# Half of a graph attention kernel's adjacency loads on GpSimd's queue instead of SyncE's

## Chip, cores and metric

The kernel runs on one core of a Trainium2 chip. The metric is the device time of one execution in microseconds. The kernel before is given by the median of three runs, and its profile is a further execution.

## What is computed

The reference is one graph attention layer on 4096 nodes with 128 features, with a residual. Cut to what matters:

```python
h = jnp.maximum(_layernorm(x), 0.0)                    # x: 4096 x 128 f32
H = h @ W_w.T + W_b
e = (H @ a_src)[:, None] + (H @ a_dst)[None, :] + a_b  # 4096 x 4096
e = jnp.where(adj == 0, -jnp.inf, e)                   # adj: 4096 x 4096 int32
e = jnp.where(e >= 0, e, 0.2 * e)
out = x + jax.nn.softmax(e, axis=1) @ H
```

The adjacency is 64 MB of int32 and is read once.

## The kernel before

The exponential of a leaky sum is split into products of row factors and column factors: on each side of the sign of s + t the weight of an edge is a product. So the large matrix is needed only as two 0/1 masks (an edge with a positive sum, an edge with a negative one), and TensorE multiplies the masks by tables `BD` that hold H times the column factors in a high and a low part.

The work runs in C = 8 supersteps of 512 output rows, each of 8 steps of 512 columns. The adjacency of a superstep comes as 8 half tiles `raw` (128 x 2 x 1024 int32, 1 MB), in a ring of RING = 4. One half tile is four transfers of 256 KB, one for each column quarter: quarter q goes to partitions 32q to 32q + 31 (`load`, L229 to L232). All are issued by SyncE (SP). A slot is loaded again when ScalarE has converted it to bytes (`bytes_of`, L361 to L367, which counts `raw_converted`; each transfer adds 16 to `raw_in` of its slot, four transfers are FILL). VectorE turns the bytes by transposes into `AT` (`turn`, L453, counted in `halves_turned`).

The loads run one superstep ahead: in step r of superstep m ScalarE converts half tile 8m + r + 8. Step 0 of a superstep needs all eight of its halves turned.

A step on the engines: ScalarE writes one or two sign planes into `lo_mask` (`signs_of`, L327) and VectorE the other three or two (L571, so 20 in a superstep); VectorE makes the masks from `AT` and the signs (L579, L582); TensorE does 32 matmuls (L911, L913) into eight PSUM banks. At r = EVICT = 9 (step 1 of the superstep after) ScalarE and VectorE take the sums out (L379, L635). At r = DIVIDE = 6 of the next superstep VectorE divides (`divide`, L660 to L669), GpSimd adds the residual in four instructions (L822), and SP stores four 64 KB tiles (`store`, L246 to L250).

SP's program order in the steady stage is: four stores of superstep m, each behind a wait on `res_ready`, then the eight half tiles from AHEAD = 26 on (`loads`, L252 to L256), each behind a wait on `raw_converted`. Its first twelve half tiles go out before that (L235 to L238), without a store between.

GpSimd normalises part of x, and in superstep 0 it makes the tables with VectorE and ScalarE: for each c `low_B(c)` (L793), a wait for `D_ready`, and `product(c + 2)` (L785), since `prod` has three buffers. ScalarE's `tables_hi(c)` (L357) and VectorE's `tables_lo(c)` (L621) stand between. VectorE's masks of step c wait for `B_ready` of c, that is for `low_B(c)`. After that GpSimd has the residual adds alone (L818 to L824).

## Time and profile before

| | |
|---|---|
| median of three runs | 355.05 us (354.21 to 357.53) |
| the profiled execution | 356.57 us, its span 354.7 us |
| mean granted TensorE clock in it | 0.968 |
| PE / DVE / ACT / POOL busy in the span | 76% / 80% / 64% / 16% |
| HBM read / written | 69.34 MB / 2.10 MB |
| share of the queue of DMA packets, as a share of 16 engines' span | 83.5% |
| 256 loads of the adjacency, 256 KB each: median from issue to landing | 10.8 us |

The span is the time from the first to the last instruction of the profiled execution. PE is TensorE, DVE VectorE, ACT ScalarE, POOL GpSimd, SP SyncE. Busy shares are means over stages with different limits; an instruction that only issues a transfer is not counted as busy.

### The profile page before, as it was taken

To read this page: it belongs to the slowest core of one execution; us is meant where nothing else is said; L and a number is where in the kernel's file an instruction comes from. 1 tells how busy PE (TensorE), PEld (TensorE's weight loads), DVE (VectorE), ACT (ScalarE), POOL (GpSimd) and SP (SyncE) were. 2 spreads that over 40 slices of the span, in tenths; PEclk is the share of its full clock that TensorE was granted. 3 is DMA by queue.
4 is the path that set the end of the run, shared out by engine and by line. 5 is a ranking of instruction groups with operands and counts; after the bars stand their busy time and mean duration, and the time that the engine had idled before them with its cause. 6 is when DMAs were issued, how large, how long until landed. Compare 5 with 4: busy or idle time off the path is not lost.

```text
span 354.7 us, 6906 instructions
## 1 busy us (share of the span) xinstructions
PE 270.4 (76%) x2230; PEld 224.6 (63%) x2230; DVE 282.2 (80%) x613; ACT 226.1 (64%) x227; POOL 57.0 (16%) x67
## 2 busy tenths in 40 slices
PE   0817978665999897887968795879785878789992
PEld 0805836454877776666757684668574767678881
DVE  3787789999999896779677975799479867799924
ACT  3163889977488784668666756667666746765201
POOL 0062029876000200020000100020002000200202
PEclk9965998899999999999999999999999999999998
DMA  6999999996939989998999989998999799700001
GB/s 199 242 243 244 230 255 261 277 280 165 229 85 244 245 211 243 242 240 198 248 241 237 229 218 238 239 237 201 242 239 239 196 240 238 176 19 1 18 12 31
DMA packets 26142, 71.60 MB, mean 202 GB/s; under 512 B 4496, under 2 KB 8720, under 8 KB 26128
## 3 DMA queue, kind: packets, MB, share of 16 engines
q1 hardware_dynamic: 26128, 71.46, 83.5%
q14 instruction: 10, 0.08, 0.1%
q8 instruction: 4, 0.07, 0.1%
HBM read 69.34 MB, written 2.10 MB: 201 GB/s over the span
## 4 chain that ended last, share of the span: by engine, by line
DMA 23%; SPq 17%; PE 14%; issue 8%; DVE 7%; ACT 5%; POOL 1%; ACTq 0%; POOLq 0%; DVEq 0%
DMA raw<-in_adj 23%; SPq L232 13%; PE ps L911 7%; PE ps L913 7%; SPq L250 4%; ACT lo_mask L327 3%; ACT adj L366 2%; DVE lo_mask L579 2%; DVE attn L667 1%; POOL res L822 1%; DVE tot L660 1%; DVE hi_mask L582 1%; DVE lo_mask L571 1%; DVE acc L684 0%; DVE AT L453 0%
## 5 line engine op out<-in xcount | busy, mean ns | idle before, releaser
L911 PE MATMUL ps<-BD,hi_mask 128*128 128x258 f16 x1024 | 232.5, 273 | 54.2 <-DVE hi_mask L582 49.8
L913 PE MATMUL ps<-BD,lo_mask 128*128 128x258 f16 x1024 | 232.6, 275 | 0.0
L911 PEld LDWEIGHTS ps<-BD,hi_mask 128*128 128x128 fp8e4 x1024 | 100.7, 98 | 77.7 <-issue 63.9
L366 ACT ACTIVATE adj<-raw 128x2048 fp8e4<-128x2048 int32 x56 | 106.5, 1906 | 61.1 <-DMA raw<-in_adj 61.1
L913 PEld LDWEIGHTS ps<-BD,lo_mask 128*128 128x128 fp8e4 x1024 | 100.1, 98 | 14.9
L571 DVE TENSOR_SCALAR lo_mask<-s_bc,nt_col 128x512 uint8<-128x512 f32 (+1 forms) x160 | 84.2, 591 | 0.0
L327 ACT ACTIVATE lo_mask<-s_bc,H 128x512 int8 (+1 forms) x96 | 76.8, 854 | 9.9 <-PE ps L913 9.9
L453 DVE STREAM_TRANSPOSE AT<-adj 128x256 uint32<-128x256 uint32 x128 | 48.8, 419 | 32.0 <-ACT adj L366 31.8
L822 POOL TENSOR_TENSOR res<-attn,x_sb 128x128 f32<-128x128 f32 x32 | 17.4, 568 | 246.9 <-DVE attn L667 232.9
L579 DVE SCALAR_TENSOR_TENSOR lo_mask<-AT,lo_mask 128x512 uint32<-128x512 uint32 x64 | 44.5, 695 | 10.2 <-ACT lo_mask L327 8.9
L582 DVE SCALAR_TENSOR_TENSOR hi_mask<-AT,lo_mask 128x512 uint32<-128x512 uint32 x64 | 48.1, 751 | 2.2
L379 ACT ACTIVATE ga<-ps,AC_col 128x258 f32<-128x258 f32 x32 | 14.0, 468 | 20.3 <-PE ps L913 20.1
L785 POOL TENSOR_TENSOR xn<-H,BD_col 128x516 f32<-128x516 f32 x15 | 20.6, 1396 | 26.9 <-ACT BD_col L336 22.1
L295 ACT ACTIVATE adj<-raw 128x2048 fp8e4<-128x2048 int32 x7 | 13.4, 1908 | 14.0 <-DMA raw<-in_adj 14.0
L859 PE MATMUL ps<-small,xn 128*128 128x128 f32 x32 | 6.3, 332 | 9.9 <-DVE xn L536 9.9
L635 DVE SCALAR_TENSOR_TENSOR acc<-ps,AC_col,ga 128x258 f32<-128x258 f32 x28 | 11.9, 476 | 0.8 <-ACT ga L379 0.7
L846 PE MATMUL ps<-AT,w_src_bc 128*128 128x512 f32 x16 | 10.6, 773 | 1.8 <-ACT s_bc L308 1.7
L859 PEld LDWEIGHTS ps<-small,xn 128*128 128x128 f32 x32 | 4.7, 172 | 10.5 <-DVE xn L536 10.5
L793 POOL TENSOR_TENSOR BD<-xn,BD 128x516 f16<-128x516 f32 x8 | 11.0, 1380 | 0.0
L357 ACT ACTIVATE BD<-xn 128x1032 f16<-128x1032 f32 x7 | 7.5, 1067 | 5.4 <-POOL xn L785 5.2
L465 DVE BATCH_NORM_STATS2 stats<-x_sb 128x6 f32<-128x128 f32 x32 | 6.9, 278 | 5.0 <-DMA x_sb<-in_x 5.0
L871 PEld LDWEIGHTS ps<-w_aug,AT 128*128 128x128 f32 x64 | 8.8, 209 | 2.9 <-issue 2.1
(94 smaller groups left out, 115.4 us busy)
## 6 DMA issues: line engine op xcount, KB each, us to landing
raw<-in_adj SPq DMA_DIRECT2D x256, 256.0 KB, 10.8
x_sb<-in_x SPq DMA_DIRECT2D x16, 128.0 KB, 3.0
out<-res SPq DMA_DIRECT2D x32, 64.0 KB
small<-in_weights SPq DMA_DIRECT2D x1, 132.5 KB, 2.3
```

The lines of the kernel that those rows point to most:

```text
L232: sp.dma_start(raw[B * q:B * q + B, h % RING], adj_q[c, k, pair, q]).then_inc(raw_in[h % RING], 16)
L250: sp.dma_start(out_rows[m, k], res[:, k, :]).then_inc(res_stored[k], 16)
L327: last = nc.scalar.activation(signs[:, k], s_bc[:, bass.ds(ss * 512, 512)], ACT.Sign, bias=H[:, K * c + k, T_:T_ + 1])
L366: nc.scalar.activation(adj8[:, r % RING, :], raw[:, r % RING].rearrange("p s j -> p (s j)"), ACT.Sign, saturate=False).then_inc(raw_conver ...
L453: last = V.transpose(at_v[:, parity, r // 2, 2 * (r % 2) + i], adj8[:, r % RING, 1024 * i:1024 * i + 1024].bitcast(u32) .rearrange("p (c b ...
L571: last = V.tensor_scalar(signs[:, k], s_bc[:, bass.ds(ss * 512, 512)], nt_col[:, K * c + k:K * c + k + 1], ONE8, ALU.is_lt, ALU.mult)
L579: V.scalar_tensor_tensor(out=lo_mask[:, r % RING], in0=adjT, scalar=EDGE, in1=lo_mask[:, r % RING], op0=ALU.bitwise_and, op1=ALU.bitwise_a ...
L582: V.scalar_tensor_tensor(out=hi_mask[:, r % RING], in0=adjT, scalar=EDGE, in1=lo_mask[:, r % RING], op0=ALU.bitwise_and, op1=ALU.bitwise_x ...
L785: last = nc.gpsimd.tensor_tensor(prod[:, c % PRODS, part], H[:, K * c:K * c + K, 0:PAD], BD_col[:, part, K * c:K * c + K].unsqueeze(2).to_ ...
L822: nc.gpsimd.tensor_tensor(res[:, k, :], attn[:, k, :], x_sb[:, bass.ds(4 * m + k, 1), :].rearrange("p o f -> p (o f)"), ALU.add).then_inc( ...
L911: T.matmul(ps[:, g, 0:2 * PAD], his[:, k, P * g:P * g + P], tables[:, K * c + k, 0], start=first, stop=final)
L913: last = T.matmul(ps[:, 4 + g, 0:2 * PAD], los[:, k, P * g:P * g + P], tables[:, K * c + k, 1], start=first, stop=final)
```

## The change

The first twelve half tiles (FIRST = 8 + RING) stay with SP in all four quarters. From the thirteenth on SP issues quarters 0 and 1 and GpSimd quarters 2 and 3. GpSimd's transfers count on semaphores of their own, `raw_by_pool`, so `bytes_of` waits for half of the earlier amount on `raw_in` and for as much on `raw_by_pool`. GpSimd's program gets the loads in three places: one half tile behind each round of the table stage (c = 1 to 7), the rest up to AHEAD behind that stage, and eight half tiles behind the four residual adds of each superstep. The residual adds themselves stay as they are.

```diff
     QUADRANTS = (0, 2, 1, 3)
+    SP_PART, POOL_PART = (0, 1), (2, 3)
+    FIRST = 8 + RING
...
+        raw_by_pool = [sem(f"raw_by_pool{i}") for i in range(RING)]
...
-            def load(h, c, k, pair):
+            def load(h, c, k, pair, part):
 
-                for q in QUADRANTS:
+                for q in part:
                     sp.dma_start(raw[B * q:B * q + B, h % RING], adj_q[c, k, pair, q]).then_inc(raw_in[h % RING], 16)
...
-            for h in range(8 + RING):
+            for h in range(FIRST):
                 if h >= RING:
                     sp.wait_ge(*converted(h - RING))
-                load(h, h // 8, h % 8 // 2, h % 2)
+                load(h, h // 8, h % 8 // 2, h % 2, QUADRANTS)
...
                         sp.wait_ge(raw_converted, 8 * m + (r - RING))
-                        load(r, m + r // 8, r % 8 // 2, r % 2)
+                        load(r, m + r // 8, r % 8 // 2, r % 2, SP_PART)
 
-                loads(0, 8 + RING, AHEAD)
+                loads(0, FIRST, AHEAD)
...
-                def bytes_of(m, r):
+                def bytes_of(m, r, first=False):
 
-                    act.wait_ge(raw_in[r % RING], m * (2 * FILL) + (FILL * (r // RING) + 3 * FILL))
+                    if r < RING and first:
+                        act.wait_ge(raw_in[r % RING], 3 * FILL)
+                    else:
+                        act.wait_ge(raw_in[r % RING], m * FILL + (FILL // 2 * (r // RING) + 3 * FILL))
+                        act.wait_ge(raw_by_pool[r % RING], m * FILL + FILL // 2 * (r // RING))
                     act.wait_ge(halves_turned, 8 * m + (r + 5))
...
+                def loads(m, r0, r1):
+
+                    for r in range(r0, r1):
+                        pool.wait_ge(raw_converted, 8 * m + (r - RING))
+                        for q in POOL_PART:
+                            pool.dma_start(raw[B * q:B * q + B, r % RING],
+                                           adj_q[m + r // 8, r % 8 // 2, r % 2, q]).then_inc(raw_by_pool[r % RING], 16)
+
+                def residual(m):
+
                     for k in range(K):
                         pool.wait_ge(attn_ready, 4 * m + (k + 1))
...
+                pool.sem_inc(res_ready, 4)
+                product(2)
+                for c in range(1, C):
+                    low_B(c)
+                    if c + 2 < C:
+
+                        pool.wait_ge(B_ready, c)
+                        pool.wait_ge(D_ready, c)
+                        product(c + 2)
+                    loads(0, FIRST - 1 + c, FIRST + c)
+                loads(0, FIRST + C - 1, AHEAD)
+                with pool.Fori(0, FULL) as m:
+                    residual(m)
+                    loads(m, AHEAD, AHEAD + 8)
+                residual(FULL)
+                loads(FULL, AHEAD, 8 * (C - FULL))
+                for m in range(FULL + 1, C):
+                    residual(m)
```

## Rows read from the trace of the kernel before

**Rows 1.** The page: the span in 40 equal slices, DMA share in tenths, rate

```profile
DMA  6999999996939989998999989998999799700001
GB/s 199 242 243 244 230 255 261 277 280 165 229 85 244 245 211 243 242 240 198 248 241 237 229 218 238 239 237 201 242 239 239 196 240 238 176 19 1 18 12 31
```

**Rows 2.** Windows: length, each engine's busy time and instructions, clock, DMA share, rate

```profile
core 0: us, PE busy (x) PEld busy (x) DVE busy (x) ACT busy (x) POOL busy (x), PEclk, DMA share, GB/s
60.00:80.00 20.00, 14.06 (x109) 11.07 (x107) 19.90 (x24) 17.34 (x16) 16.67 (x13) 0.91 1.03 278
214.00:240.00 26.00, 18.29 (x159) 15.26 (x160) 20.88 (x44) 17.79 (x16) 2.23 (x4) 1.00 1.04 238
310.00:345.00 35.00, 32.99 (x295) 28.85 (x296) 28.19 (x56) 13.84 (x19) 2.23 (x4) 1.00 0.05 13
```

**Rows 3.** Waits: engine, line, what it waited for, us in total, times, longest

```profile
ACT adj L366 <- DMA raw<-in_adj: 61.1, 38, 3.5
PE ps L911 <- DVE hi_mask L582: 49.8, 27, 3.0
SPq L250 <- POOL res L822: 67.5, 17, 23.9
```

**Rows 4.** Windows around four stores, and the lowest rate at full share

```profile
240.00:244.00 4.00, 3.91 (x36) 3.17 (x33) 3.65 (x9) 3.94 (x7) 0.00 (x0) 1.00 0.56 133
244.00:246.00 2.00, 1.64 (x15) 1.47 (x16) 2.00 (x5) 1.88 (x2) 0.00 (x0) 1.00 1.02 278
258.00:260.00 2.00, 0.65 (x7) 0.59 (x7) 1.97 (x5) 1.32 (x1) 0.00 (x0) 1.00 1.00 231
```

**Rows 5.** VectorE's division, 110 to 310 us: ns min/median/max, first and last start

```profile
L660 DVE TENSOR_TENSOR tot<-acc x6: 686/690/690, 118.6 to 305.8; 128x516 f32<-128x516 f32 x6
```

**Rows 6.** VectorE: L582 from 88 to 119 us, then its timeline (start, us)

```profile
L582 DVE SCALAR_TENSOR_TENSOR hi_mask<-AT,lo_mask x9: 691/692/692, 88.0 to 118.0; 128x512 uint32<-128x512 uint32 x9
...
88.65 1.30 DVE L571 TENSOR_SCALAR lo_mask<-s_bc,nt_col 128x512 uint8<-128x512 f32 x3
...
118.60 0.69 DVE L660 TENSOR_TENSOR tot<-acc 128x516 f32<-128x516 f32 x1
...
120.89 1.91 DVE L571 TENSOR_SCALAR lo_mask<-s_bc,nt_col 128x512 uint8 x3
```

**Rows 7.** SyncE's issues: all loads by line, then chain of waits after a store

```profile
L232 SPq DMA_DIRECT2D raw<-in_adj x256: 311/317/5106, 8.7 to 295.4; - x128
DMA to landing us min/median/max: 3.4/10.8/14.7
...
237.43 5.11 SPq L232
...
242.71 0.32 SPq L232
...
243.21 0.32 SPq L232
```

**Rows 8.** GpSimd: adds and products by line, then its timeline [idle before <-releaser]

```profile
L822 POOL TENSOR_TENSOR res<-attn,x_sb x16: 499/602/639, 157.2 to 271.0; 128x128 f32<-128x128 f32 x16
L785 POOL TENSOR_TENSOR xn<-H,BD_col x10: 1228/1428/1495, 60.3 to 82.8; 128x516 f32<-128x516 f32 x10
...
67.17 1.31 POOL L793 TENSOR_TENSOR BD<-xn,BD 128x516 f16<-128x516 f32 x1
69.52 2.82 POOL L785 TENSOR_TENSOR xn<-H,BD_col 128x516 f32<-128x516 f32 x2 [1.04 <-DVE BD L621]
...
75.30 2.82 POOL L785 TENSOR_TENSOR xn<-H,BD_col 128x516 f32<-128x516 f32 x2 [1.68 <-DVE BD L621]
...
81.48 2.82 POOL L785 TENSOR_TENSOR xn<-H,BD_col 128x516 f32<-128x516 f32 x2 [2.08 <-DVE BD L621]
...
231.96 2.23 POOL L822 TENSOR_TENSOR res<-attn,x_sb 128x128 f32<-128x128 f32 x4 [35.29 <-DVE attn L667]
```

**Rows 9.** VectorE's sign operation: 88 to 119, 232 to 234.5, 76 to 86 us

```profile
L571 DVE TENSOR_SCALAR lo_mask<-s_bc,nt_col x20: 480/509/524, 88.7 to 115.0; 128x512 uint8<-128x512 f32 x13, 128x512 uint8 x7
L571 DVE TENSOR_SCALAR lo_mask<-s_bc,nt_col x3: 696/701/707, 232.6 to 233.8; 128x512 uint8 x3
L571 DVE TENSOR_SCALAR lo_mask<-s_bc,nt_col x5: 503/1299/1381, 77.1 to 84.5; 128x512 uint8<-128x512 f32 x5
```

**Rows 10.** Timeline of one step: a conversion, VectorE's masks of step 3, its next signs

```profile
69.30 0.68 DVE L579 SCALAR_TENSOR_TENSOR lo_mask<-AT,lo_mask 128x512 uint32<-128x512 uint32 x1
...
212.38 1.91 ACT L366 ACTIVATE adj<-raw 128x2048 fp8e4<-128x2048 int32 x1 [3.51 <-DMA raw<-in_adj]
216.49 0.91 DVE L571 TENSOR_SCALAR lo_mask<-s_bc,nt_col 128x512 uint8 x2
```

More of the change, by code:

```diff
@@ L385, in step @@
                     if turn and r != EVICT:
-                        bytes_of(m, r - lag)
+                        bytes_of(m, r - lag, first=build and r - lag < RING)
                     act.wait_ge(steps_used, 8 * m + (r + 1))
```

17 lines of the change are left out of this document (8 added, 9 removed).

## The prediction

> **What bounds the kernel now.** I read four views in this order. First the page's slices [rows 1]: the DMA row shows how much of the time the 16 DMA engines work, and the reader sees nines nearly without break until slice 35 of 40, then nearly nothing. So the loads of the adjacency set the time until about 310 us, and what follows is a tail without loads. Second, the windows [rows 2]: between 214 and 240 us the DMA engines are full and carry 238 GB/s, while VectorE works 20.88 of 26 us and TensorE 18.29 of 26. In the tail (310 to 345 us) TensorE works 32.99 of 35 us. The middle is bound by the transfer, the tail by TensorE. Third, the waits [rows 3]: ScalarE's conversions wait 61.1 us for `raw`, TensorE 49.8 us for the masks that come of them, and SyncE's queue sits 67.5 us on its store waits. Fourth, small windows around one block of four stores [rows 4]: from 240 to 244 us, when those stores pass, the rate falls to 133 GB/s and is back at 278 right after.
>
> The period follows from VectorE's division, which runs once for each superstep: six of them from 118.6 to 305.8 us, so (305.8 - 118.6) / 5 = 37.44 us [rows 5]. The sum agrees: one superstep loads 8 half tiles of 4 x 256 KB = 8.389 MB, which takes 35.2 us at 238 GB/s, and the stores' stretch loses 4 us x (238 - 133) / 238 = 1.8 us. That makes 37.0 us.
>
> What would the period be if loads did not bind it? Between 88.0 and 118.0 us the loads are not the limit (VectorE works nearly without a break) and no GpSimd instruction runs: nine L582 there mean eight steps in 29.95 us, and the division with what follows takes 120.89 - 118.60 = 2.29 us more [rows 6]. So the compute floor is 32.24 us, 5.2 us under the period.
>
> **The change, part by part.**
>
> *SyncE issues half as many loads in the steady stage.* One issue is 0.32 us, and in the burst after a store the issues stand 0.50 us apart [rows 7]. SP issues 16 fewer for each superstep, 8.0 us of its queue. This is off the path: SP waits 67.5 us in total for the adds [rows 3] and a transfer lands 10.8 us after its issue (median), with about three half tiles queued ahead of it in the DMA engines. That queue hides the issues, so I count nothing; without it, the burst of 8.0 us would lie bare and halving it would be worth up to 8 us a superstep.
>
> *GpSimd issues the other 16, 8 half tiles x 2.* The trace of before has no transfer issued from GpSimd, so its price is bounded: below by SP's 0.32 us, above by GpSimd's long products, 1.43 us (median), plus the 0.18 us that SP spends between issues (0.50 - 0.32), so 1.61 us. I take the row of the shortest GpSimd instruction, the residual add, 0.60 us, plus 0.18 us: 0.78 us an issue, 1.57 us a half tile [rows 8]. For a superstep that is 12.5 us (5 to 26 us) beside 2.2 us of adds. GpSimd stands idle for the rest of 37.44 us, so its queue is no bound until an issue costs (37.44 - 2.2) / 16 = 2.2 us.
>
> *Order on GpSimd.* Its loads stand behind the four adds of the superstep, as SP's stood behind the four stores. At 231.9 us the adds begin, they end at 234.2 us; SP's first load after the stores began at 237.43 us and took 5.11 us to issue [rows 7, 8]. So GpSimd's half of that tile leaves about 3 us before SP's did and can fill part of the stores' stretch. The bounds are none and all of the 1.8 us; I take half, 0.9 us.
>
> *Two queues instead of one.* What rate the DMA engines reach when two queues feed them the two halves of the partitions, the trace does not show directly. It shows that 238 GB/s is no ceiling: the same transfers ran at 278 GB/s from 60 to 80 us [rows 2] and again for 2 us after the stores [rows 4]. Bounds: 231 GB/s (the lowest window at full share) and 278 GB/s. I take a rate of at least 255 GB/s, about midway, since a second queue has other packets to offer when the first one's are held up. At that rate the loads need 32.9 + 0.9 = 33.8 us for a superstep.
>
> *VectorE beside a busy GpSimd.* This speaks against the change. VectorE's sign operation L571 takes 0.51 us with GpSimd idle (20 of them from 88.7 to 115.0 us), 0.70 us beside the short adds, and 1.30 us (median) beside the long products [rows 9]. The surcharge is 0.19 or 0.79 us; the lower bound is nothing, since a queue's issue need not touch what L571 needs. An issue is nearest to the short adds, so I charge each of the 16 issues one sign operation delayed by 0.19 us: 3.1 us. While loads bind, the cover is better: a conversion ends at 214.29 us and releases the slot, and VectorE then does transposes and masks until the next signs at 216.49 us [rows 10], 2.2 us in which both issues (1.57 us) fit. Where VectorE binds, that order is lost, hence the full charge. Period: 32.24 + 3.1 = 35.36 us, above the loads' 33.8 us, so VectorE's chain becomes the bound. For the loads 8.389 MB / (35.36 - 0.9) us = 243 GB/s would already do.
> The other way round, an issue could wait for VectorE: three signs in a row take 1.30 us [rows 6], so 0.78 + 1.30 = 2.1 us an issue and 16 x 2.1 + 2.2 = 35.8 us for a superstep, still under 37.44 us.
> The Trainium skill (SBUF — State Buffer, section "SBUF: two separate sides") has the rule behind that: a transfer issued from GpSimd has its descriptors written by GpSimd's cores, which are locked out while VectorE runs an operation in a two-port mode. The rows agree that signs and GpSimd hold each other up; that an issue is caught in it no run here shows. By the page's example, 3.1 us for an overlapped transfer, the estimate is 16 x 3.1 + 2.2 = 52 us for a superstep, and the time some 70 us longer.
>
> *The build stage.* From c = 1 on, each round of GpSimd's tables (L785, L793) gains one half tile's issues. Until 68.5 us GpSimd runs them back to back; the low parts that end there were needed by VectorE's masks at 69.30 us [rows 10], so 0.8 us is spare. Two rounds carry issues by then: 2 x 1.57 - 0.8 = 2.3 us late. The rounds after have GpSimd idle for 1.68 and 2.08 us [rows 8], which covers 1.57 us each. VectorE is full here [rows 2], and steps release loads, so 2.3 us passes to the end. Bounds: 0.5 us at 0.32 us an issue; at 1.61 us, 2 x 3.2 - 0.8 + (3.2 - 1.7) + (3.2 - 2.1) = 8.2 us.
>
> *Extra waits.* ScalarE waits on two counters for a half tile instead of one: the later part counts, and behind it stand ScalarE's signs and evictions, for which VectorE and TensorE wait. GpSimd waits for each conversion before its two issues; behind it stand the next adds, which SP's stores need, and VectorE's division only a superstep later, so some 35 us cover it. In the tail nothing changes: no load is left.
>
> **The sum.** Five periods shrink by 37.44 - 35.36 = 2.08 us: -10.4 us; the build stage gives +2.3 us. That is -8.1 us against the profiled execution's span of 354.7 us, so 346.6 us. Its own time was 356.57 us (1.9 us lie around the span) and the median of the runs 355.05 us; I put the difference on the median: 347.0 us.
>
> **Rivals.**
> *The rate stays at 238 GB/s.* All transfers run on the same 16 engines, full already [rows 2]; against it stand the 278 GB/s rows. Only the stores' stretch shrinks, by 0.9 us: 5 x 0.9 = 4.5 us saved, 2.3 lost: 352.9 us, between 346 and 363 us with the bounds of those terms.
> The Trainium skill (DMA: Bandwidth & Descriptors, section "Issuing engines are not separate DMA queues") has that rule: issuing from several engines saves only the time to issue. By it the sum ends at this rival's time; the full DMA share agrees with it, the 278 GB/s rows leave it open.
>
> *GpSimd and VectorE hold each other up (the other side).* Place: L571 in each step. It decides from a surcharge of (37.44 - 32.24) / 20 = 0.26 us on each of the 20 sign operations of a superstep, between the two measured ones. If half of them pay 0.79 us, the period is 40.1 us: +13.4 us, with the build stage 371 us; with the upper build term 377 us. For it: 1.30 us beside long products. Against it: the 2.2 us of cover.
>
> *Two queues slow each other.* For it: in the stores' stretch, where two kinds of packets share the engines, 133 GB/s pass. Against it: 278 GB/s right behind. At 231 GB/s with the store stretch as it is, 36.3 us instead of 35.2 us of loads: 5 x 1.1 + 2.3 us, 363 us; every further 10 GB/s below costs about 8 us, so 371 us at 221. It decides at a rate under 238 GB/s.
>
> That the change does nothing is no case: the code moves 16 of 32 load issues of each superstep.
>
> **Chances.** Forecast 0.46 (own range 329, with no surcharge and no build loss, to 353, with the upper build term); same rate 0.24; the collision of GpSimd and VectorE 0.20; slower rate 0.10. About 1% is what a measurement can tell from no change: 351.5 to 358.6 us. Faster: nearly all of the forecast (0.41) and less than half of the second (0.10), 0.51. Same: 0.05 + 0.12 + 0.04 + 0.01 = 0.22. Slower: 0.27, of which 0.16 are collision and 0.085 the slower rate. The range 331 to 367 us leaves out the best end of the forecast (0.04) and the upper halves of the last two (0.16).
>
> **What the changed profile would show.** Rate: 20 us windows between 120 and 300 us at 255 GB/s or more, with a DMA share that may fall under 1.0 as VectorE takes over; 238 GB/s there would make the second case. Price of an issue: GpSimd's queue rows, 0.78 us, and its idle time. Surcharge: the median of L571 in the steady stage, 0.70 us or less against 0.51. Period: the division's first and last start, 35.4 us apart. Build stage: the first division about 2.3 us after 118.6 us. The forecast is wrong if an issue costs over 2.2 us, if L571's mean surcharge passes 0.26 us, or if the rate does not rise.

## The result, and the profile after

The changed kernel is slower.

| | before | after |
|---|---|---|
| median (lowest to highest, runs) | 356.7 us (351.21 to 360.15, 10) | 370.0 us (366.9 to 373.09, 10) |
| ratio of after to before, 95% interval | | 1.0439 (1.0385 to 1.0493) |
| span of the profiled execution | 354.7 us | 367.1 us |

The forecast was 347.0 us with a range of 331 to 367 us, so both the direction and the range were missed. The span grew by 12.4 us. I find those 12.4 us first, going from the start of the span to its end, and then ask of each piece why.

VectorE's division marks the supersteps. Its group between 110 and 315 us of the changed kernel (ns min/median/max, first and last start):

```profile
L667 DVE TENSOR_TENSOR tot<-acc x6: 685/690/691, 126.1 to 312.4; 128x516 f32<-128x516 f32 x6
```

Against [rows 5] the first one is 126.1 - 118.6 = 7.5 us late. The five periods behind it are (312.4 - 126.1) / 5 = 37.25 us each instead of 37.44 us, which is 0.9 us off all five together, where the prediction had 10.4 us. The rest of the loss lies at the end. The line of the block's last instructions in the changed kernel (DRAIN is the instruction with which each engine closes its program: ns, start in us):

```profile
L82 POOLq DRAIN  x1: 9077/9077/9077, 357.8 to 357.8; - x1
L82 SPq DRAIN  x1: 13/13/13, 361.1 to 361.1; - x1
```

All engines are done by 361.1 us, and GpSimd's closing DRAIN lasts until 366.9 us. Before, it took 0.42 us from 350.8 us on, and SP's, from 354.4 us, was last. From the sixth division to the start of GpSimd's DRAIN it is 45.4 us (45.0 before), and from there to the end 9.3 us (3.9 before). So the sum is 7.5 - 0.9 + 0.4 + 5.4 = 12.4 us. There are three things to explain: a late start, periods that did not shrink, and a long end.

The windows that answer to [rows 2], of the changed kernel (length, busy time of each engine, granted clock, DMA share, GB/s):

```profile
60.00:80.00 20.00, 15.06 (x96) 11.29 (x96) 19.90 (x22) 16.28 (x15) 16.42 (x17) 0.74 0.99 223
214.00:240.00 26.00, 18.35 (x147) 15.07 (x145) 17.45 (x39) 15.30 (x14) 8.17 (x15) 0.87 0.99 231
310.00:345.00 35.00, 35.00 (x315) 30.57 (x314) 33.18 (x69) 18.13 (x23) 4.05 (x8) 1.00 0.11 27
```

The table stage loads at 223 GB/s instead of 278. The window from 214 to 240 us (231 instead of 238 GB/s) lies at another place of a superstep in the two kernels, so for the steady stage a longer one is better: 120 to 280 us, first of the changed kernel and then of the kernel before.

```profile
120.00:280.00 160.00, 133.23 (x1103) 111.42 (x1101) 125.11 (x271) 111.08 (x104) 49.88 (x89) 0.93 1.01 238
120.00:280.00 160.00, 126.80 (x1103) 105.89 (x1102) 125.65 (x270) 109.50 (x103) 11.13 (x20) 1.00 0.98 231
```

There the changed kernel carries 238 GB/s and the one before 231 GB/s, so the second queue adds no more than 3%. The waits of the changed kernel that answer to [rows 3] (engine, line, what it waited for, us in total, times, longest):

```profile
POOL raw L821 <- ACT adj L373: 132.6, 38, 12.6
ACT adj L373 <- DMA raw<-in_adj: 51.1, 24, 8.7
PE ps L937 <- DVE hi_mask L589: 46.4, 14, 8.2
```

ScalarE's conversions wait less in sum than before (51.1 against 61.1 us), but in fewer and longer pieces: the longest is 8.7 us, where it was 3.5 us. This shape is the first clue. The loads come in a burst, and then there is nothing for a long time.

Where such a gap comes from stands in the chain of waits. From the changed kernel (start, us, what):

```profile
201.88 0.62 SPq L253
202.75 0.54 SPq L253
...
203.60 10.09 SPq L235
213.87 8.70 DMA raw<-in_adj
...
227.17 0.60 ACT lo_mask L330
```

SP issues the stores of the superstep (L253 is the store), and its next load (L235) takes 10.09 us to issue instead of 0.32 us. The transfer issued next lands 8.70 us later, at 222.6 us. Behind the first five blocks of stores that load takes 2.56, 6.20, 10.09, 2.06 (here the fourth store took 7.21 us) and 11.31 us; before it was 3.40 to 5.11 us (the 5.11 us stand in [rows 7]). Counted from the start of the first store to the end of that load's issue, SP is held 6.1 to 14.2 us here and was held 9.2 to 10.3 us before. So a blocked SP queue is not new. New is that half of the loads no longer stands behind it.

Both kinds of stretch show in the DMA view, by queue (packets, MB, share of 16 engines; q1 is SP's queue, q0 GpSimd's). From 120 to 130 us, ahead of the first block of stores, and from 145 to 149 us, behind it, in the changed kernel:

```profile
DMA packets 883, 2.90 MB, mean 290 GB/s; under 512 B 174, under 2 KB 174, under 8 KB 883
q1 hardware_dynamic: 445, 1.47, 52.1%
q0 software_dynamic: 438, 1.43, 51.4%
...
DMA packets 262, 0.85 MB, mean 212 GB/s; under 512 B 55, under 2 KB 55, under 8 KB 262
q1 hardware_dynamic: 259, 0.85, 104.9%
q0 software_dynamic: 3, 0.00, 0.1%
```

In both the engines are full. With both queues in equal parts they carry 290 GB/s. With SP's queue alone they carry 212 GB/s, which is less than the 238 GB/s of the kernel before. There one queue walks the quarters in the order 0, 2, 1, 3 and so changes between the halves of the partitions; here a queue that is alone stays in one half. The difference holds beyond these two windows. Of the 90 windows of 2 us from 120 to 300 us, 80 have full engines (the two queues' shares add up to over 97%). In 21 of them one queue has under a tenth of the two shares, and the rate is 207 to 254 GB/s, 224 in the mean, whichever queue runs; in another 21 both have 46% or more, and it is 225 to 309 GB/s, 276 in the mean.

### The profile page after: what moved, and what is told of

It reads as the page before. It is cut to its first block, busy times and chain, and to the rows that moved or that the text cites. A ratio compares the mean times of both kernels' runs of the same rounds, so it can differ in the third digit from the quotient of the medians.

```text
span 367.1 us, 6951 instructions
## 1 busy us (share of the span) xinstructions
PE 281.2 (77%) x2230; PEld 233.3 (64%) x2230; DVE 285.8 (78%) x613; ACT 225.6 (61%) x227; POOL 113.5 (31%) x171
## 4 chain that ended last, share of the span: by engine, by line
DMA 22%; issue 21%; SPq 10%; DVE 6%; PE 5%; ACT 5%; POOL 2%; ACTq 1%; POOLq 0%; DVEq 0%
DMA raw<-in_adj 21%; SPq L235 7%; SPq L253 3%; PE ps L937 3%; ACT adj L373 3%; PE ps L939 3%; ACT lo_mask L330 3%; DVE lo_mask L578 2%; DVE lo_mask L586 1%; DMA out<-res 1%; DVE attn L674 1%; POOL res L829 1%; DVE AT L460 1%; DVE tot L667 1%; DVE hi_mask L589 0%
## 5 line engine op out<-in xcount | busy, mean ns | idle before, releaser
L937 PE MATMUL ps<-BD,hi_mask 128*128 128x258 f16 x1024 | 245.2, 284 | 50.0 <-DVE hi_mask L589 46.4
L939 PE MATMUL ps<-BD,lo_mask 128*128 128x258 f16 x1024 | 245.0, 285 | 0.0
L937 PEld LDWEIGHTS ps<-BD,hi_mask 128*128 128x128 fp8e4 x1024 | 104.5, 102 | 72.2 <-issue 54.5
L373 ACT ACTIVATE adj<-raw 128x2048 fp8e4<-128x2048 int32 x56 | 106.2, 1900 | 51.7 <-DMA raw<-in_adj 51.1
L939 PEld LDWEIGHTS ps<-BD,lo_mask 128*128 128x128 fp8e4 x1024 | 103.6, 101 | 18.7
L821 POOL DMA_DIRECT2D raw<-in_adj x104 | 59.0, 570 | 134.2 <-ACT adj L373 132.6
L578 DVE TENSOR_SCALAR lo_mask<-s_bc,nt_col 128x512 uint8<-128x512 f32 (+1 forms) x160 | 85.4, 598 | 0.0
L460 DVE STREAM_TRANSPOSE AT<-adj 128x256 uint32<-128x256 uint32 x128 | 48.6, 417 | 35.0 <-ACT adj L373 34.9
L586 DVE SCALAR_TENSOR_TENSOR lo_mask<-AT,lo_mask 128x512 uint32<-128x512 uint32 x64 | 48.8, 763 | 6.0 <-ACT lo_mask L330 5.3
L589 DVE SCALAR_TENSOR_TENSOR hi_mask<-AT,lo_mask 128x512 uint32<-128x512 uint32 x64 | 47.2, 737 | 2.2
L386 ACT ACTIVATE ga<-ps,AC_col 128x258 f32<-128x258 f32 x32 | 15.1, 475 | 29.4 <-PE ps L939 29.4
L792 POOL TENSOR_TENSOR xn<-H,BD_col 128x516 f32<-128x516 f32 x15 | 19.7, 1334 | 28.0 <-ACT BD_col L339 22.3
L642 DVE SCALAR_TENSOR_TENSOR acc<-ps,AC_col,ga 128x258 f32<-128x258 f32 x28 | 12.8, 481 | 5.0 <-ACT ga L386 4.9
```

The costliest lines, as they stand in the source:

```text
L373: nc.scalar.activation(adj8[:, r % RING, :], raw[:, r % RING].rearrange("p s j -> p (s j)"), ACT.Sign, saturate=False).then_inc(raw_conver ...
L460: last = V.transpose(at_v[:, parity, r // 2, 2 * (r % 2) + i], adj8[:, r % RING, 1024 * i:1024 * i + 1024].bitcast(u32) .rearrange("p (c b ...
L578: last = V.tensor_scalar(signs[:, k], s_bc[:, bass.ds(ss * 512, 512)], nt_col[:, K * c + k:K * c + k + 1], ONE8, ALU.is_lt, ALU.mult)
L586: V.scalar_tensor_tensor(out=lo_mask[:, r % RING], in0=adjT, scalar=EDGE, in1=lo_mask[:, r % RING], op0=ALU.bitwise_and, op1=ALU.bitwise_a ...
L589: V.scalar_tensor_tensor(out=hi_mask[:, r % RING], in0=adjT, scalar=EDGE, in1=lo_mask[:, r % RING], op0=ALU.bitwise_and, op1=ALU.bitwise_x ...
L792: last = nc.gpsimd.tensor_tensor(prod[:, c % PRODS, part], H[:, K * c:K * c + K, 0:PAD], BD_col[:, part, K * c:K * c + K].unsqueeze(2).to_ ...
```

## The experiments

Three theories stood at the start: the late first division comes from GpSimd's issues in the table stage; the long end comes from GpSimd's transfers having to be cleared at its DRAIN; and the periods stay because the stores put the two queues out of step. The rival of the third was that two queues just carry no more than one, or that GpSimd's issues slow VectorE's signs.

### The table stage

`FIRST` is raised to 19, and GpSimd's loads in the table stage are gone:

```diff
+    FIRST = 19
...
-                    loads(0, FIRST - 1 + c, FIRST + c)
-                loads(0, FIRST + C - 1, AHEAD)
+                loads(0, FIRST, AHEAD)
```

> The same split, but GpSimd's part begins with half tile 19 instead of 12, so that GpSimd issues nothing while it makes the tables. Reading of the two traces: 7.5 us of the loss lie ahead of the first division (126.1 against 118.6 us). Theory A (in the table stage GpSimd's issues lengthen the stretches in which VectorE's signs and masks stand still): the first division is back at 118.6 to 119.5 us and the time falls by about 7 us against the changed kernel, to about 363 us. Rival B (the loss comes from the transfers of the steady stage, and the table stage is only where it shows first): the time stays at 368 us or more.

Measured: 364.39 us, ratio 1.0218 (1.0152 to 1.0285), span 360.3 us. Its divisions:

```profile
L669 DVE TENSOR_TENSOR tot<-acc x6: 687/690/691, 118.7 to 305.5; 128x516 f32<-128x516 f32 x6
```

The first division is back at 118.7 us, so the late start comes from GpSimd's loads in that stage, though perhaps not all 7.5 us of it. In the traces of the changed kernel and the one before, VectorE's second mask of a step (L589, before L582) is 1.7 us late already ahead of GpSimd's first load at 63.16 us (56.97 against 55.24 us). It is 6.4 us late at 94.45 us (88.04 before) and stays so for seven steps more. So 4.7 us come while GpSimd makes the tables and issues. The other 2.8 us lie ahead of that and in the step before the division; they are of the size by which executions of one kernel differ (351 to 360 us for the kernel before). The granted clock from 60 to 80 us is 0.75 in this kernel, as low as in the changed one (0.74), so the clock does not explain the delay. The periods stay at 37.36 us. How the loads do it is read from the timelines of the changed kernel, VectorE's first and then GpSimd's, and then VectorE's of the kernel before (start, us, instruction):

```profile
63.69 4.88 DVE L586 SCALAR_TENSOR_TENSOR lo_mask<-AT,lo_mask 128x512 uint32<-128x512 uint32 x1
...
74.64 2.84 DVE L578 TENSOR_SCALAR lo_mask<-s_bc,nt_col 128x512 uint8<-128x512 f32 x2
...
80.68 3.92 DVE L578 TENSOR_SCALAR lo_mask<-s_bc,nt_col 128x512 uint8<-128x512 f32 x3
...
87.81 3.84 DVE L578 TENSOR_SCALAR lo_mask<-s_bc,nt_col 128x512 uint8<-128x512 f32 x2
...
63.16 1.25 POOL L821 DMA_DIRECT2D raw<-in_adj  x2
...
67.52 1.11 POOL L821 DMA_DIRECT2D raw<-in_adj  x2
```

```profile
62.05 1.53 DVE L579 SCALAR_TENSOR_TENSOR lo_mask<-AT,lo_mask 128x512 uint32<-128x512 uint32 x1
...
72.05 1.89 DVE L571 TENSOR_SCALAR lo_mask<-s_bc,nt_col 128x512 uint8<-128x512 f32 x2
...
77.14 2.97 DVE L571 TENSOR_SCALAR lo_mask<-s_bc,nt_col 128x512 uint8<-128x512 f32 x3
...
83.31 2.58 DVE L571 TENSOR_SCALAR lo_mask<-s_bc,nt_col 128x512 uint8<-128x512 f32 x2
```

The first mask takes 4.88 us here; the same one took 1.53 us before, beside products without issues. It ends at 68.57 us, close to the end of GpSimd's second pair of issues (67.52 + 1.11 = 68.63 us). Most of these 3.35 us are given back at once: the instructions right behind it are shorter than before, and VectorE is 2.6 us late a round later. What stays is the signs of the three rounds behind: 2.84, 3.92 and 3.84 us in one piece, against 1.89, 2.97 and 2.58 us before, 3.2 us together. That VectorE waited for GpSimd's issues there is read from these times; which of the instructions held it was not tried by itself.

### GpSimd's end

Two kernels. In the first, only quarters 2 and 3 of half tile 19 go through GpSimd, two transfers in all, on the kernel before; in the second, the changed kernel gets a DRAIN right behind GpSimd's last load, while the tail is still running:

```diff
+                         load(r, m + r // 8, r % 8 // 2, r % 2,
+                              SP_PART if isinstance(m, int) and r == ONE else QUADRANTS)
```

> The kernel before, with quarters 2 and 3 of one single half tile (19, behind the tables) issued by GpSimd. The changed kernel's last instruction on GpSimd, a drain, takes 9.08 us against 0.42 us, and the end comes 5.4 us later by it. Theory A (the drain costs that as soon as GpSimd has issued any transfer): the drain takes about 9 us again and the time is 5 to 6 us over the kernel before, about 361 us. Rival B (it grows with the number of transfers, 104 in the changed kernel): with 2 transfers the drain is under 1 us and the time is that of the kernel before, within 1 us.

```diff
                 loads(FULL, AHEAD, 8 * (C - FULL))
+                pool.drain()
```

> The changed kernel with one drain more on GpSimd, right behind its last load, at about 304 us, when GpSimd has nothing to do for 8 us. Theory A (what the drain waits for is work that is left over from the transfers and is done once): the drain at the end is back near 0.4 us and the time falls by about 5.4 us, to about 364.5 us. Rival B (each drain costs 9 us once GpSimd has issued a transfer): the last drain is still about 9 us and the time stays at 370 us.

With two transfers the ratio is 0.9921 (0.9873 to 0.9969), and the closing DRAIN takes 0.60 us, against 0.42 us with none. With 90 (the kernel that starts at half tile 19) it takes 7.93 us, with 104 (the changed kernel) 9.08 us. So in these four kernels it grows with the number of transfers. With the early DRAIN, 365.32 us, ratio 1.0221 (1.0153 to 1.0289). Its two DRAINs:

```profile
L849 POOLq DRAIN  x1: 13848/13848/13848, 307.2 to 307.2; - x1
...
L82 POOLq DRAIN  x1: 560/560/560, 361.2 to 361.2; - x1
```

The early one takes 13.8 us, during which GpSimd has nothing else to do, and the closing one is back at 0.56 us. The median is 4.7 us under the changed kernel's and the ratio 2.2% lower (some 7.8 us); the 5.4 us that the trace puts at the end lie between.

### What two queues carry

Transfers alone, in five stages of twelve half tiles, with no compute (one run):

> Only the transfers: x is copied to the output, nothing else is computed, and 60 of the 64 half tiles are loaded in five stages of 12, four half tiles deep as in the kernel, each stage by other queues: SyncE alone; SyncE 0, 1 with GpSimd 2, 3; SyncE 0, 2 with GpSimd 1, 3; SyncE 0, 1 with ScalarE 2, 3; SyncE 0, 2 with ScalarE 1, 3. Theory A (a second queue with the other half of the partitions lets the engines carry more): stage 1 runs at 238 to 245 GB/s, stages 2 and 4 at 265 GB/s or more. Rival B (all queues share full engines): all five stages lie within 3% of each other. Rival C (it is the partitions and not the queues): stages 2 and 4 are faster than 3 and 5.

The windows of that kernel, one for each stage (length, GpSimd's busy time, clock, DMA share, GB/s):

```profile
20.00:60.00 40.00, 0.00 (x0) 1.00 1.04 243
70.00:100.00 30.00, 8.36 (x16) 1.00 1.03 315
110.00:150.00 40.00, 10.29 (x20) 1.00 1.03 240
170.00:200.00 30.00, 0.00 (x0) 1.00 1.03 317
210.00:260.00 50.00, 0.00 (x0) 1.00 1.03 223
```

SP alone carries 243 GB/s. SP with quarters 0 and 1 and a second queue with 2 and 3 carry 315 GB/s with GpSimd and 317 GB/s with ScalarE as the second. Split the other way (0, 2 and 1, 3), where both queues begin in the same half, they carry 240 and 223 GB/s. So in these transfers it is not the second queue by itself that helps but that the two halves of the partitions are written at the same time. The Trainium skill (DMA: Bandwidth & Descriptors, section "Issuing engines are not separate DMA queues") says that a second issuing engine saves only issue time: the 240 GB/s agree, the 315 GB/s do not. The Trainium skill (SBUF — State Buffer, section "Door 1: The DMA port swizzle") says that the rate depends on how many of SBUF's 16 ports a transfer's partitions reach, and that partitions 64 apart use different ports: the 315 against 240 GB/s agree.

The rate that the prediction hoped for is there, then, and more. The question was what eats it in the kernel.

### Without stores

The stores of the steady stage are left out, first in the kernel before, then in the kernel that starts at half tile 19 (with the waits that belong to them; one run each):

```diff
                 with sp.Fori(0, FULL) as m:
-                    store(m)
+                    for k in range(K):
+                        sp.sem_inc(res_stored[k], 16)
```

> The kernel before without the stores of supersteps 0 to 4 (and without SyncE's waits for them); the three later supersteps are stored. It shows what the stores cost where one queue does all. All theories: the stretch at a low rate in each superstep is gone, the loads run at 238 to 243 GB/s throughout, so a period of 8.389 MB / 0.24 = 35 us instead of 37.4 us, and about 12 us less in all.

> The split from half tile 19 on (run e1), again without the stores of supersteps 0 to 4. Alone, two queues with the two halves of the partitions carried 315 GB/s, in the kernel 234. Theory A (the four stores in SyncE's queue hold SyncE's part back, the two queues get out of step, and what is out of step runs at the rate of one half of the partitions): without them the rate between 120 and 300 us rises to what the rest of the kernel can take, the period falls to VectorE's 32 to 33.5 us, and the time by some 20 us against e1's 364 us, to about 343 us. Rival B (the ring of four and the conversions put the queues out of step by themselves): the rate stays under 245 GB/s and the period at 35 us or more.

Divisions without stores, in the one-queue kernel and then in the two-queue kernel, and the window from 120 to 280 us of the second:

```profile
L662 DVE TENSOR_TENSOR tot<-acc x6: 689/689/690, 120.3 to 295.8; 128x516 f32<-128x516 f32 x6
```

```profile
L671 DVE TENSOR_TENSOR tot<-acc x6: 689/690/691, 122.1 to 273.3; 128x516 f32<-128x516 f32 x6
```

```profile
120.00:280.00 160.00, 151.04 (x1330) 129.75 (x1328) 149.99 (x327) 135.97 (x129) 56.18 (x101) 0.99 0.99 267
```

One queue: (295.8 - 120.3) / 5 = 35.1 us, against 37.44 us with stores. Two queues: (273.3 - 122.1) / 5 = 30.2 us, against 37.36 us with stores. So two queues are worth 4.9 us a superstep as long as nothing is stored, and the loads are then no longer alone the bound: VectorE is busy for 149.99 of 160 us and TensorE for 151.04, and ScalarE's conversions wait 9.5 us for loads in that window, where they waited 49.1 us before. The stores, with the waits for them, cost 2.3 us a superstep with one queue and 7.1 us with two. Both spans, 346.0 and 326.2 us, are far under the ones with stores. This settles it against the two rivals of the third theory: neither a rate that cannot rise nor VectorE beside GpSimd's issues keeps the periods long.

### Which part of a store costs

Four 64 KB stores a superstep stand ahead of eight half tiles of loads in SP's queue. They can be moved or merged. First they go to ScalarE's queue, in the kernel before and with two queues (there with the early DRAIN, as in all kernels from here on in which GpSimd loads):

```diff
+                    if r == STORE and not (isinstance(m, int) and m == 0):
+                        for k in range(K):
+                            act.wait_ge(res_ready, 4 * m + (k + 1))
+                            act.dma_start(out_rows[m - 1, k], res[:, k, :]).then_inc(res_stored[k], 16)
```

> The kernel before (SyncE issues all loads) with the stores of supersteps 0 to 5 issued from ScalarE's queue, two steps after the division. Theory A (what a store costs before is the passing of its packets and not SyncE's wait for the adds): the packets still pass, beside the loads now, and the period falls by 1 us at most, to 36.4 us or more; the time is 350 us or more. Rival C (SyncE's waits and its blocked issue are what costs): the period falls to 35.2 us, the time to 344 us.

> The split from half tile 19 on (e1), the drain behind GpSimd's last load (e3), and the stores of supersteps 0 to 5 from ScalarE's queue, so that SyncE and GpSimd issue loads alone until the last two supersteps. Theory A (the stores in one of the two load queues put them out of step): the rate between 120 and 300 us is over 250 GB/s, the period 33 to 34.5 us, and the time 364 - 5 - 5 x 3.4 = about 342 us, under the kernel before. Rival B (the stores' packets cost the same from any queue, or the queues get out of step anyway): the period stays at 36.5 us or more and the time at 358 us.

Then the four merged into one store of 128 x 2 KB, again for one queue and for two:

```diff
+                        sp.wait_ge(res_ready, 4 * m + 8)
+                        sp.dma_start(out_tiles[m], res[:].rearrange("p k f -> p (k f)")).then_inc(res_stored[0], 16)
```

> The kernel before, with the four stores of a superstep made one: the four rows of a partition lie behind each other in the output, so one transfer of 128 x 2 KB replaces four of 128 x 512 B (only the last superstep keeps its four). SyncE still waits for the adds at the same place. Theory A (the store's 512 packets of 512 B are what costs): the period falls from 37.4 to 35.2 to 35.6 us and the time by about 10 us, to 346 us. Rival B (SyncE's wait for the adds costs): the period stays within 0.5 us of 37.4 us.

> The split from half tile 19 on (e1) with the drain behind GpSimd's last load (e3) and the single store of e9 in SyncE's queue. Theory A (the many packets of the stores put the two queues out of step): SyncE's issue behind a store takes under 1 us, the rate between 120 and 280 us is 260 GB/s or more, the period VectorE's 32.3 to 33.5 us, the time about 328 us, 14 us under e8. Rival B (SyncE's place behind the adds puts them out of step, however small the store is): the period stays at 36 us or more, the time at 355 us or more.

> e10 with other quarters: SyncE loads 0 and 2, GpSimd 1 and 3, so that each queue reaches both halves of the partitions. Alone that carried 241 GB/s. Theory A (the gain comes from each queue keeping to its own half of the partitions): the rate between 120 and 280 us is at most 243 GB/s, the period 34.5 us or more, and the time 12 us or more over e10. Rival C (two queues help in the kernel whatever they load): within 4 us of e10.

And the loads pulled ahead of the store by two half tiles on SP and one on GpSimd, with one store (two queues, then one) and with four:

```diff
+    SP_AHEAD, POOL_AHEAD = AHEAD + 2, AHEAD + 1
...
-                    loads(m, AHEAD, AHEAD + 8)
+                    loads(m, SP_AHEAD, SP_AHEAD + 8)
```

> e10 with another order: SyncE issues two half tiles more ahead of each store, GpSimd one more ahead of its four adds, so that neither stands waiting for the division with released loads behind it. Theory A (that wait puts the queues out of step, and a queue that is alone reaches only half the partitions, at 217 GB/s): the rate between 120 and 280 us rises to 262 GB/s or more, the period falls from 35.6 to 32.3 to 33.5 us, the time from 348 to about 333 us. Rival B (the store's packets or the ring of four do it): the period stays within 0.7 us of e10's 35.6 us.

> The control with one queue: e9 (all loads from SyncE, one store for each superstep) with two half tiles more ahead of each store. Theory A: with one queue nothing can get out of step, the load queue is deep enough to cover the wait, and the period stays at e9's 36.7 us or goes to 35 us at best, which is 8.389 MB at 240 GB/s; the time is 344 to 352 us.

> e14 with the four stores of 64 KB again (128 x 512 B each). Theory A (the wait in front of the loads is the larger part): the period lies nearer to e14's than to e10's, under 35 us. Rival B (the 512 B packets and SyncE's issue blocked behind them put the queues out of step by themselves): SyncE's load behind a store takes 5 us or more again and the period is 36 us or more.

| stores | one queue: ratio (95%) | two queues: ratio (95%) | two queues: period |
|---|---|---|---|
| four, ahead of the loads | 1 | 1.0218 (1.0152 to 1.0285), closing DRAIN 7.9 us | 37.36 us |
| four, from ScalarE | 0.9789 (0.9656 to 0.9922) | 0.9594 (0.9504 to 0.9683) | 33.8 us |
| one, ahead of the loads | 0.9842 (0.979 to 0.9894) | 0.9722 (0.9673 to 0.9772) | 35.6 us |
| one, behind two half tiles | 0.9751 (0.9658 to 0.9843) | 0.96 (0.9526 to 0.9674) | 34.6 us |
| four, behind two half tiles | | one run of 341.48 us | 34.2 us |
| one, halves swapped (0, 2 and 1, 3) | | one run of 345.7 us | 34.5 us |

One merged store takes 0.6 us to issue, and no load behind it is slow to issue (0.47 us at most). Still its period is 35.6 us, far above the 30.2 us of the kernel without stores, near which it would lie if the blocked issue were the whole cost. Several of these runs came out between the theories set against each other: one store with one queue (36.7 us), one store with two queues (35.6 us) and one store behind two half tiles (34.6 us), so each of them removes a part of the cost only. The run with four stores behind two half tiles shows that a blocked issue costs nothing visible where released loads stand ahead of it: its four stores hold SP's queue for 8.0 to 11.0 us in each superstep, and its period is no longer than with one store there.

The swapped halves missed too: I expected them slower by what they lose in the kernel of transfers alone, and they are not. The traces show a reason. In 2 us windows from 120 to 290 us with full engines and one queue at under a quarter of the two shares, the swapped kernel carries 246 GB/s in the mean (25 windows) and the one with separate halves 222 GB/s (24 windows): a lone swapped queue still visits both halves. With both queues at 46% or more they are alike, at 263 and 267 GB/s.

Stores from ScalarE block that engine's queue instead of SP's. ScalarE's timeline in its two-queue kernel (start, us, instruction; the last two fields of the last row are the idle time before it and what ended it):

```profile
196.43 7.50 ACTq L401 DMA_DIRECT2D out<-res  x2
204.07 1.57 ACT L330 ACTIVATE lo_mask<-s_bc,H 128x512 int8 x2 [7.00 <-issue]
```

The second pair of stores takes 7.50 us to issue, and ScalarE's next signs wait 7.00 us behind it.

Open after that was whether the remaining 34.6 - 30.2 = 4.4 us come from SP's wait for GpSimd's adds, during which GpSimd's loads go on, or from the store's own writes. Two kernels take one of them away, from the one with one store behind two half tiles (one run each; both leave seven of the eight supersteps out of the output):

```diff
-                        sp.wait_ge(res_ready, 4 * m + 8)
-                        sp.dma_start(out_tiles[m], res[:].rearrange("p k f -> p (k f)")).then_inc(res_stored[0], 16)
+                        sp.dma_start(out_tiles[m], x_sb[:, 0:4, :].rearrange("p k f -> p (k f)")).then_inc(res_stored[0], 16)
```

> Edit to the kernel with one store per superstep behind two half tiles of loads: for the first seven supersteps SyncE stores the input x from its own buffer in place of the result, so it does not wait for GpSimd's adds, and GpSimd does not wait for the store (seven of eight supersteps of the output are left out; the adds are still computed). The store's traffic and its place in the queue stay. Two parts of the 34.57 - 30.25 = 4.3 us that a superstep takes beyond the kernel without any stores are to be told apart. Theory A (the wait: SyncE's half of the loads stands behind the adds while GpSimd's goes on, and the two get out of step): five periods fall to about 30.3 us each, span about 321 us. Theory B (the store's own writes among the loads): five periods stay at 34.6 us, span about 342 us. Between them the share of each is read off by proportion.

```diff
                         sp.wait_ge(res_ready, 4 * m + 8)
-                        sp.dma_start(out_tiles[m], res[:].rearrange("p k f -> p (k f)")).then_inc(res_stored[0], 16)
```

> Edit to the kernel with one store per superstep behind two half tiles of loads: SyncE still waits for the adds of the superstep, but issues no store for the first seven supersteps (seven of eight supersteps of the output are left out), and GpSimd does not wait for a store. The wait stays, the store's writes are gone. Theory A (the wait holds the loads): five periods stay at about 34.6 us each, span about 342 us. Theory B (the store's own writes): five periods fall to about 30.3 us, span about 321 us. If both this and the run with the store but no wait lie near 30.3 us, only the two together cost; if both lie near 34.6 us, either is enough.

Divisions of the kernel with the store and no wait, and of the one with the wait and no store:

```profile
L674 DVE TENSOR_TENSOR tot<-acc x6: 685/688/690, 122.0 to 294.6; 128x516 f32<-128x516 f32 x6
```

```profile
L674 DVE TENSOR_TENSOR tot<-acc x6: 686/690/691, 120.3 to 275.1; 128x516 f32<-128x516 f32 x6
```

Store without wait: (294.6 - 122.0) / 5 = 34.5 us, span 344.1 us, as if nothing had been taken away. Wait without store: (275.1 - 120.3) / 5 = 31.0 us, span 323.4 us. So it is the store that costs. Whether by its bytes or by its place in one of the two load queues, these two runs do not tell apart.

About the wait they say little, because it was already gone. In the kernel with one store behind two half tiles SP does not wait for the adds in these five supersteps: they end at 125.1, 158.6, 193.4, 228.3 and 263.7 us, and SP issues the store at 126.5, 159.9, 194.5, 229.0 and 263.9 us, 0.2 to 0.6 us behind its last load. What a wait costs is seen in the order before that, with one store ahead of the loads: there SP waits 27.3 us for the adds in five supersteps, and the period is 35.6 us instead of 34.6 us (GpSimd's order differs by one half tile too).

In the kernel with the store and no wait, windows ahead of a store, at it, and behind it:

```profile
164.00:168.00 4.00, 4.00 (x36) 3.42 (x34) 3.97 (x10) 1.52 (x3) 1.18 (x2) 0.93 1.03 271
172.00:174.00 2.00, 2.00 (x21) 1.75 (x19) 1.97 (x6) 2.00 (x2) 0.51 (x1) 1.00 0.70 190
174.00:184.00 10.00, 10.00 (x92) 8.73 (x90) 9.65 (x22) 7.15 (x7) 4.13 (x8) 1.00 1.02 241
```

The dip itself, 190 GB/s at a share of 0.70, is over in 2 us. The more expensive part is the 10 us behind it at full share and 241 GB/s instead of 271. The engines are busy, and the two queues are out of step: their shares are 51.7% and 51.4% from 164 to 166 us, but SP's is 93.9% against 2.2% from 174 to 176 us, and then they swing, 39.6% against 64.6%, 60.8% against 40.6%, 43.2% against 61.4% in steps of 2 us. From the packet records, a 4 KB packet takes about 245 ns ahead of the store and 265 to 307 ns from 176 to 184 us. By these rates the dip loses 2 us x (271 - 190) / 271 = 0.6 us and the stretch behind it 1.1 us, so this one store accounts for about half of the 3.6 us by which the two periods differ; the rest is not placed. Why it takes so long until the two queues are even again is not settled either. The two-queue kernel without stores also falls to 221 to 242 GB/s once a superstep, behind a wait of 6.5 to 6.9 us of GpSimd for a conversion, and is even again after 6 to 8 us.

### A version that beats both

ScalarE in place of GpSimd for quarters 2 and 3, with one store ahead of the loads and then behind two half tiles. GpSimd's instructions are then as before, and so is its closing DRAIN (0.42 us):

```diff
+                    act.wait_ge(raw_converted, 8 * m + (r - RING))
+                    for q in ACT_PART:
+                        act.dma_start(raw[B * q:B * q + B, r % RING],
+                                      adj_q[m + r // 8, r % 8 // 2, r % 2, q]).then_inc(raw_in[r % RING], 16)
```

> The single store of e9, and quarters 2 and 3 from ScalarE's queue instead of GpSimd's, from half tile 12 on, each behind the signs of the step that converted. Alone, ScalarE's queue with the upper half of the partitions carried 317 GB/s beside SyncE's. Theory A (any second queue will do): the period is VectorE's or ScalarE's, 32.3 to 34 us, and without GpSimd's drain and without its hold on VectorE in the table stage the time is 325 to 335 us. Rival B (ScalarE cannot carry the issues: 25.6 us of work in a period and 16 issues of 0.4 us or more): the period is 35 us or more.

> e11 (SyncE quarters 0 and 1, ScalarE 2 and 3, one store for each superstep) with two half tiles more ahead of each store on SyncE. Theory A (any second queue will do if the two keep step): the rate between 120 and 280 us is 262 GB/s or more, the period under 34 us, the time 330 to 338 us. Rival B (ScalarE's issues come too late in its program, behind its signs): the period stays at e11's 35 us.

The first took 348.19 us, ratio 0.9745 (0.9696 to 0.9794), period 34.9 us. The second took 339.35 us, ratio 0.9477 (0.9411 to 0.9543), period 33.6 us, and is the fastest of all that write the whole output. Its window:

```profile
120.00:280.00 160.00, 144.47 (x1270) 122.49 (x1268) 139.73 (x302) 123.15 (x115) 11.17 (x20) 1.00 1.02 265
```

265 GB/s at full share, while the changed kernel has 238 GB/s in the same window. The first kernel missed what its theory said (a period of 32.3 to 34 us, 325 to 335 us in all); the second has the period and the rate that its theory said and is a little over its time (330 to 338 us). Its period is still 3.4 us above the 30.2 us reached without stores; that the store takes them here too was not tried.

## Why the prediction was wrong, step by step

*What bounds the kernel* was right: the loads did, and with them relieved VectorE is nearly full, as the two-queue kernel without stores shows (149.99 of 160 us, TensorE 151.04).

*The rate step* failed, and with it the sum. "A rate of at least 255 GB/s" was taken as a property of two queues. It is one of two queues in step: 276 GB/s in the mean of the windows with nearly equal parts, but 224 GB/s with one queue alone in its half, below the 231 GB/s that the kernel before has from 120 to 280 us. The changed kernel spends its time between the two, and its mean in the same window is 238 GB/s. The five periods, counted at -10.4 us, gave -0.9 us.

*The store stretch* failed in sign, and it is the cause of the former: without stores the rate is 267 GB/s. I let GpSimd's earlier start fill half of 1.8 us, a gain of 0.9 us a superstep. Measured, the stores cost 7.1 us with two queues and 2.3 us with one. The row that could have warned me was cited: SP's load behind the stores took 5.11 us to issue [rows 7]. I used it only to say how early GpSimd would be, and did not ask what GpSimd's half is worth while SP's half stands still. A conversion needs both halves, so GpSimd soon waits as well (132.6 us in total in the waits after).

*VectorE's floor and surcharge* were too high. I had 32.24 + 3.1 = 35.36 us; without stores 30.2 us were reached, GpSimd's issues included. The signs between 130 and 310 us of the changed kernel:

```profile
L578 DVE TENSOR_SCALAR lo_mask<-s_bc,nt_col x98: 473/509/711, 129.6 to 310.0; 128x512 uint8 x71, 128x512 uint8<-128x512 f32 x27
```

The median is 0.509 us, as with GpSimd idle in [rows 9], and the means of its two forms are 0.534 and 0.527 us, where the kernel before has 0.533 and 0.545 us in the same window: no surcharge is to be seen in the steady stage. In this the error did no harm, since the loads stayed the bound.

*The price of an issue* was right within its bounds. The page's line of GpSimd's loads in the changed kernel (busy us, mean ns, then idle time before them):

```profile
L821 POOL DMA_DIRECT2D raw<-in_adj x104 | 59.0, 570 | 134.2 <-ACT adj L373 132.6
```

0.57 us instead of 0.78 us, and GpSimd's queue was no bound.

*The build stage* had the right sign and was too small: 7.5 us instead of 2.3 us, 4.7 us of them clearly in that stage, and either is within the upper bound of 8.2 us. I counted the issues as a delay of GpSimd's tables and did not count that VectorE's own signs and masks take longer beside them (one mask 4.88 us instead of 1.53 us, the signs of three rounds 3.2 us more).

*GpSimd's end* was not in the sum at all. "In the tail nothing changes: no load is left" is the step that failed: no load is left there, but the DRAIN went from 0.42 to 9.08 us and the end came 5.4 us later.

*The rivals.* "GpSimd and VectorE hold each other up" had 371 us, near the 370.0 us measured, by a mechanism that the steady stage does not show; only the build stage has it, so that nearness is luck. "Two queues slow each other" (363 us) comes nearest to what happened, at the place it named, the stores' stretch, though with another price. "The rate stays at 238 GB/s" has the mean right for a reason that is wrong: 315 GB/s were to be had.

## What to carry to other kernels

When a load is split over two queues by halves of the partitions, a tile is there when its later half is, and here a queue alone in its half was slower in the mean (224 GB/s) than one queue that walks both (231 GB/s with its stores, 240 GB/s without); so look first at what stands in one of the two queues and not in the other, here the stores. Put them behind loads that are already released, and count what the second issuing engine pays elsewhere: GpSimd's run in the table stage and its closing DRAIN cost more here than the second queue gave. Where an issue is blocked in the trace of before, ask what it will hold back once half of the loads goes past it; it is no gap that the new queue fills for nothing.

## What was unexpected of the hardware

- Two queues that write the two halves of the partitions at the same time carry 315 to 317 GB/s, one queue 243 GB/s, two queues in the same half 223 to 240 GB/s; in the changed kernel, one queue nearly alone in one half, 207 to 254 GB/s, 224 in the mean.
- GpSimd's closing DRAIN takes 0.42 us with no transfer issued by GpSimd, 0.60 us with 2, 7.93 us with 90 and 9.08 us with 104, long after the last has landed.
- Four stores of 64 KB (512 bytes a partition) block the queue that issues them, SP's or ScalarE's: one of them or the load behind them took up to 11.31 us to issue. One store of 256 KB (2 KB a partition) took 0.6 us and blocked nothing, and with two load queues it still cost 3.6 us a superstep ((294.6 - 122.0) / 5 = 34.52 us with it, (275.1 - 120.3) / 5 = 30.96 us without).
- Where TensorE ran out of masks, the granted clock fell behind it. Two windows of the changed kernel, with no matmul in them:

```profile
222.00:224.00 2.00, 0.00 (x0) 0.00 (x0) 0.00 (x0) 1.16 (x1) 0.00 (x0) 1.00 1.08 289
224.00:226.00 2.00, 0.00 (x0) 0.00 (x0) 1.16 (x3) 2.00 (x3) 0.53 (x1) 0.65 0.61 127
```

It is 1.00 (2.4 GHz) in the first and a mean of 0.65 in the second, so mostly at the level of 1.2 GHz; from 214 to 240 us the mean is 0.87, where the kernel before had 1.00 [rows 2]. From 120 to 280 us TensorE is busy for 133.23 us here and for 126.80 us before, with 1103 matmuls in the trace of each. How much of a period that is worth was not tried by itself: the loads were the bound, and the two-queue kernel without stores had 0.99.
